# Second product four pairs behind the first, turns, lists and outputs in groups, W1 copied four pairs ahead

## The chip, the cores and the metric

One core of one Trainium2 chip runs the program. The time is device time in microseconds (us) of one execution, as the median of the runs. Beside it stands one execution taken by the hardware profiler, from which all rows come.

## The reference

Two transformer layers over 2048 tokens of width 128. Layer 0 is attention and a mixture of eight experts that choose tokens; layer 1 is attention with a latent and a mixture of 16 experts in which each token chooses four. Each half ends in a residual sum and a layer norm. The change touches the last mixture alone:

```python
diff = x[:, :, None, :] - keys
dist2 = jnp.sum(diff * diff, axis=-1)
logits = -dist2 + jnp.einsum('bld,ed->ble', x, rw) + rb
topv, topi = jax.lax.top_k(logits, TOP_K)
w = jax.nn.softmax(topv, axis=-1)
hidden = jax.nn.gelu(jnp.einsum('bld,efd->blef', x, w1) + b1, approximate=False)
exp_out = jnp.einsum('blef,edf->bled', hidden, w2) + b2
sel = jnp.take_along_axis(exp_out, topi[..., None], axis=2)
fused = jnp.sum(w[..., None] * sel, axis=2)
```

Experts are 128 to 512 to 128 wide, in float32. The kernel computes only the four chosen experts of each token.

## The kernel before

After layer 1's attention the 2048 x 4 choices are sorted by expert into 8192 slots, 64 tiles (`NJT[1]`) of 128 slots. A tile can hold slots of more than one expert; a *pair* is one tile with one expert, and there are 79 (`NPAIR`). Pair p works on the tile p less its expert's number, so it needs no tile beyond p. For each tile and pair the engines do this:

- **List** (TensorE `row_list_of`, L1259; VectorE `row_indicator`, L2093, and `row_listed`, L2101): which token stands in each slot. VectorE makes an indicator, TensorE multiplies it (two small fp16 products, L1265), VectorE turns the product into row numbers with a comparison and sum, a copy and a cast.
- **Gather** (GpSimd `row_gather`, L749, indirect DMA L757): fetches the 128 rows from DRAM into one of eight buffers (`XRING`). Tile t needs its list, and the buffer of tile t - 8 turned and owned.
- **Turn** (TensorE `row_turn`, L1269; ScalarE `row_in`, L1570): transposes the rows and copies them into a ring of 32 tiles. VectorE `row_owned` (L2111) reads gates and slot numbers from the same rows.
- **First product** (TensorE `pair_first`, L1276, line L1284): four products with a copy of W1 that ScalarE makes per pair (`expert_copied`, L1579). ScalarE applies gelu (`pair_hidden`, L1586, line L1592).
- **Second product** (TensorE `pair_second`, L1288, line L1294) and VectorE's sum of the gated result into a ring of 32 sums (`pair_sum`, L2139, line L2150).
- **Scatter** (GpSimd `row_scatter`, L760, indirect DMA L766): writes a tile's sums to DRAM. Tile t needs the sums of the pairs up to t + 15, and the scatter of tile t - 4 landed.

The order is written out by hand. TensorE's step p is `pair_first(p)`, then the turns `TURNS[p]`, the lists `LISTS[p]` and `pair_second(p - 2)` (`pair_steps`, L1299). Up to tile 31 the turns run 11 in 16 steps; later `turn_step` is min(t - 2, 21 + 11/8 of a step per tile), which gives step 61 for tile 63. ScalarE's step p is the row copies of `TURNS[p - 1]`, the gelu of pair p, then the W1 copy of pair p + 3 (L1596). VectorE follows in the same steps (L2153). GpSimd runs one loop (L822): gathers 0 to 31, then scatter t and gather t + 32 in turn, t from 0 to 63. Each engine works its list in order and waits in place on semaphores.

When all is scattered, SyncE brings the four choices back from DRAM as four slices (`choices_in`, L612), each once its tiles are scattered; VectorE sums them (`choices_summed`, L1998), adds the bias product (`gate_bias`, L1179, from `gateT`, L182), normalises, and the result goes out.

## Time and profile before

| | us |
|---|---|
| median of 3 runs | 649.38 |
| lowest and highest run | 646.65 and 649.55 |
| the profiled execution's own time | 648.5 |
| its span, first to last instruction | 646.7 |
| first product of pair 0 (from the span's start) | 449.6 |
| last second product ends, by the start of the next product | 621.2 |
| TensorE busy, share of the span | 515.1 (80%) |
| GpSimd busy, share of the span | 322.2 (50%) |

Times in rows count from the span's start. PE is TensorE, DVE is VectorE, ACT is ScalarE, POOL is GpSimd, SP is SyncE. A TensorE product of four parts is written as 8 records. In timelines the bracket names the idle time before an instruction and what ended it; "issue" is time in which the profile shows nothing waited for.

### The profile page before, as it was taken

Reading aid. Unit: us, or ns where it says so; the run is one execution under the profiler, and the core shown is the slowest. Engines: PE = TensorE matmul, PEld = TensorE weight load, DVE = VectorE, ACT = ScalarE, POOL = GpSimd, SP = SyncE. Lnnn points to the kernel's source line nnn. Section 1 sums busy time; section 2 is a strip of 40 time slices with the busy share of each in tenths; the row PEclk is TensorE's granted clock in tenths of the full one; section 3 lists DMA queues with packets and bytes.
Section 4 is the critical chain, followed back from the end, with each engine's and each line's share of the span. In section 5 each row is a group of like instructions: output and inputs, shape, how many; then the busy total and the mean of one; then the engine's idle time right before and its main releaser. Section 6 shows DMA issues by size and latency. Waiting matters only on the chain.

```text
span 646.7 us, 15939 instructions
## 1 busy us (share of the span) xinstructions
PE 515.1 (80%) x4812; PEld 359.5 (56%) x4812; DVE 446.8 (69%) x1659; ACT 405.9 (63%) x1051; POOL 322.2 (50%) x429
## 2 busy tenths in 40 slices
PE   5679999999212985489999999924799999999970
PEld 2224454445101975344555544522789999999970
DVE  5578888973675422857899996487588778843266
ACT  2048888884100654356989988231578788899944
POOL 3766666323002677562333334334365777777740
PEclk9559999999655898576999999655699999999985
DMA  6602170002100125346431000101112212221354
GB/s 192 175 2 83 39 232 2 2 1 50 21 2 13 41 48 107 125 126 189 120 94 48 2 3 2 49 17 42 38 48 57 57 57 61 58 62 56 95 192 127
DMA packets 54358, 44.23 MB, mean 68 GB/s; under 512 B 14995, under 2 KB 44835, under 8 KB 54150
## 3 DMA queue, kind: packets, MB, share of 16 engines
...
## 4 chain that ended last, share of the span: by engine, by line
PE 67%; DVE 13%; ACT 5%; issue 5%; DMA 4%; POOL 3%; SPq 3%; ACTq 0%; POOLq 0%; DVEq 0%
PE bank L1284 12%; PE bank L1294 11%; PE bank L879 10%; PE bank L862 7%; PE bank L844 5%; PE bank L896 3%; ACT prob L1406 2%; DVE passed L1878 2%; PE bank L1080 2%; PE bank L1092 1%; PE bank L920 1%; PE bank L904 1%; PE bank L1141 1%; POOL sum L744 1%; PE bank L1238 1%
## 5 line engine op out<-in xcount | busy, mean ns | idle before, releaser
L1696 DVE TENSOR_REDUCE mx<-bank 128x2 f32<-128x512 f32 x256 | 163.4, 686 | 36.7 <-PE bank L844 35.0
L1406 ACT ACTIVATE prob<-bank 128x512 f32<-128x512 f32 x256 | 142.1, 601 | 38.8 <-PE bank L862 34.0
L1592 ACT ACTIVATE queries<-bank,prob 128x128 f32<-128x128 f32 x316 | 90.1, 368 | 31.2 <-PE bank L1284 27.8
L1284 PE MATMUL bank<-keys,prob 128*128 x632 | 88.0, 284 | 4.9 <-ACT keys L1575 4.6
L1294 PE MATMUL bank<-W,queries 128*128 x632 | 87.0, 281 | 0.0
L1284 PEld LDWEIGHTS bank<-keys,prob 128*128 128x128 f32 x632 | 79.3, 197 | 7.3 <-issue 6.7
L879 PE MATMUL bank<-prob,augs 128*32 128x256 f32 x1024 | 80.7, 401 | 1.4 <-ACT prob L1406 1.4
L844 PE MATMUL bank<-keys,queries 32*128 32x256 f16 x512 | 77.8, 292 | 4.2 <-DVE mx L1696 2.0
L757 POOL DMA_INDIRECT prob<-xs,idx_g x64 | 61.5, 961 | 39.1 <-DVE idx_g L2109 17.6
L1294 PEld LDWEIGHTS bank<-W,queries 128*128 128x128 f32 x632 | 77.7, 194 | 0.9
L766 POOL DMA_INDIRECT parts<-augs,idx_s x64 | 62.7, 979 | 21.8 <-issue 9.5
L862 PE MATMUL bank<-QT,keys 32*128 32x256 f16 x512 | 68.2, 280 | 4.0 <-ACT prob L1406 2.6
L1583 ACT COPY prob<-W 128x516 f32 x79 | 50.1, 636 | 11.2 <-issue 11.2
L2150 DVE SCALAR_TENSOR_TENSOR augs<-bank,gcol,augs 128x128 f32 x79 | 27.7, 351 | 36.7 <-PE bank L1294 29.6
L676 POOL TENSOR_TENSOR augs<-vraw,ones 128x256 f32<-128x256 f32 x16 | 11.6, 725 | 81.1 <-PE bank L879 81.1
L862 PEld LDWEIGHTS bank<-QT,keys 32*128 32x128 f16 x512 | 20.6, 93 | 53.5 <-ACT prob L1406 32.7
...
L844 PEld LDWEIGHTS bank<-keys,queries 32*128 32x128 f16 x512 | 23.1, 94 | 29.3 <-DVE mx L1696 16.9
L2105 DVE TENSOR_SCALAR_CACHE_REDUCE hit<-bank,slot_at 128x128 f32<-128x128 f32 x64 | 26.4, 412 | 17.1 <-PE bank L1265 16.4
L879 PEld LDWEIGHTS bank<-prob,augs 128*32 128x32 f32 x1024 | 22.3, 110 | 26.6 <-issue 16.0
L687 POOL TENSOR_SCALAR mv<-mv 128x2 f32<-128x2 f32 (+2 forms) x10 | 3.5, 350 | 61.7 <-DVE mv L1760 53.2
L1549 ACT COPY rt<-bank 128x128 f32<-128x128 f32 x16 | 4.3, 267 | 42.5 <-PE bank L1233 42.5
...
## 6 DMA issues: line engine op xcount, KB each, us to landing
...
prob<-xs,idx_g POOLq DMA_INDIRECT x80, 2.6
...
```

What stands on the lines that cost most here:

```text
L757: nc.gpsimd.indirect_dma_start(xg[:, q, :], None, xs[1], bass.IndirectOffsetOnAxis(idx_g[:, t:t + 1], 0)).then_inc(fetched[q], 16)
L766: nc.gpsimd.indirect_dma_start(d["parts"], bass.IndirectOffsetOnAxis(idx_s[:, t:t + 1], 0), yo2[:, t % RING, :], None).then_inc(sent[t % 4 ...
L844: last = nc.tensor.matmul(bank[S1B[u % 2]][:, L * j:L * j + L], QT[par][rows, 2 * jp + j, P * qt:P * qt + P], keyT[par][rows, 2 * jp + j, ...
L862: last = nc.tensor.matmul(st_bank(b, v)[:, L * kt:L * kt + L], keyT[par][rows, j, P * kt:P * kt + P], QT2[rows, j, :], start=True, stop=True)
L879: last = nc.tensor.matmul(bank[OTB][HP * q:HP * q + HP, L * (j % 2):L * (j % 2) + L], vaug[par][:, kt, 4 * j + q, :], prob[:, (4 * j + q) ...
L1284: last = nc.tensor.matmul(bank[2 + p % 2][:, P * f:P * f + P], wc[:, p % 4, P * f:P * f + P], xsT2[:, bass.ds(at, 1), :], start=True, stop ...
L1294: last = nc.tensor.matmul(slot_bank(6, p), hid2[:, p % 4, f, :], W[:, bass.ds(e, 1), W2AT + P * f:W2AT + P * f + P], start=(f == 0), stop= ...
L1406: nc.scalar.activation(prob[:, v % 8, :, :], st_bank(b, v)[:, :], ACT.Exp, scale=SCALE).then_inc(exp_done, 1)
L1583: nc.scalar.copy(wc[:, p % 4, :], W[:, bass.ds(e, 1), 0:W2AT].rearrange("p a f -> p (a f)")).then_inc(w1_ready, 1)
L1592: last = nc.scalar.activation(hid2[:, p % 4, f, :], bank[2 + p % 2][:, P * f:P * f + P], ACT.Gelu, bias=wc[:, p % 4, WB + f:WB + f + 1])
L1696: nc.vector.tensor_reduce(m_at, bank[S1B[u % 2]][:, :].rearrange("p (j k) -> p j k", j=2), AX.X, ALU.max).then_inc(s1_used, 1)
L2150: nc.vector.scalar_tensor_tensor(out=at, in0=bank[6 + p % 2][:, 0:P].unsqueeze(1), scalar=gcol[:, p % 8:p % 8 + 1], in1=at, op0=ALU.mult, ...
```

## The change

The second product of pair p moves from step p + 2 to step p + 4. Turned tiles are grouped ({0}, {1}, {2,3}, {4,5}, {6,7}, then fours): one bank takes the four transposes, and ScalarE copies a group at once. From tile 32 on a group is turned at step t - 3 of its first tile t, so tiles 60 to 63 at step 57. Lists from tile 6 on go in threes through one bank, with one slot copy and one cast a group. Second products write four to a bank, two banks in turn; VectorE sums a group once all four are there, at step (last pair + 5). Hidden values have four banks and eight buffers (the other half lies in XT), W1 copies a ring of five, filled four ahead. `gateT` and the third slice move to other tiles, and the load of the third slice waits also for the first product of pair 62. GpSimd's loop is unchanged.

```diff
@@ -58,22 +58,30 @@
-def turn_step(t):
-
-    if t < RING:
-        return -1 if t == 0 else -((12 - 11 * t) // 16)
-    return min(t - 2, 21 - -(4 + 11 * (t - 31)) // 8)
-
-
-def list_step(t):
-
-    if t < 6:
-        return -1
-    return 2 * (t - 6) // 3 if t < RING else t - 14
-
-
-TURNS = {p: [t for t in range(NJT[1]) if turn_step(t) == p] for p in range(-1, NPAIR + 4)}
-LISTS = {p: [t for t in range(NJT[1]) if list_step(t) == p] for p in range(-1, NPAIR + 4)}
+TURN_GROUPS = [[0], [1], [2, 3], [4, 5], [6, 7]] + [list(range(t, t + 4)) for t in range(8, NJT[1], 4)]
+FIRST_LISTS, PER_LIST = 6, 3
+LIST_GROUPS = [list(range(t, min(t + PER_LIST, NJT[1]))) for t in range(FIRST_LISTS, NJT[1], PER_LIST)]
+OUT_GROUPS = [list(range(p, p + 4)) for p in range(0, 76, 4)] + [[76, 77], [78]]
+OUT_OF = {p: (g, i) for g, group in enumerate(OUT_GROUPS) for i, p in enumerate(group)}
+SKEW, HRING, HIDRING, WRING = 4, 4, 8, 5
+
+
+def turn_step(group):
+
+    t = group[0]
+    if t < 8:
+        return {0: -1, 1: 0, 2: 1, 4: 3, 6: 4}[t]
+    return -((1 - 11 * t) // 16) if t < RING else t - 3
+
+
+def list_step(g):
+
+    return 2 * g if g < 9 else 3 * g - 8
+
+
+TURNS = {p: [g for g in TURN_GROUPS if turn_step(g) == p] for p in range(-1, NPAIR)}
+LISTS = {p: [g for g in range(len(LIST_GROUPS)) if list_step(g) == p] for p in range(-1, NPAIR + SKEW + 2)}
+SUMS = {p: [g for g, group in enumerate(OUT_GROUPS) if group[-1] + SKEW + 1 == p] for p in range(NPAIR + SKEW + 1)}
...
-        gateT = keys[0:E1, 0:TOK]
...
-        cuts = np.cumsum([0, 4 * W2AT, XRING * (P + 2 * E1)])
+        cuts = np.cumsum([0, WRING * W2AT, XRING * (P + 2 * E1)])
         part = [flat[:, int(a):int(b)] for a, b in zip(cuts[:-1], cuts[1:])]
-        wc = part[0].rearrange("p (s f) -> p s f", s=4)
+        wc = part[0].rearrange("p (s f) -> p s f", s=WRING)
+        gateT = part[0][0:E1, 0:TOK]
...
-        hid2 = queries[:, :].rearrange("p (s f c) -> p s f c", s=4, f=NF)
+        hid2 = [h[:, :].rearrange("p (s f c) -> p s f c", s=4, f=NF)[:, s, :, :] for h in (queries, XT) for s in range(4)]
...
-        slice_of = [Y[:, :, :], XB[:, :, :], XT[:, :].rearrange("p (t c) -> p t c", c=P),
+        slice_of = [Y[:, :, :], XB[:, :, :], keys[:, 0:TOK].rearrange("p (t c) -> p t c", c=P),
                     keys[:, TOK:2 * TOK].rearrange("p (t c) -> p t c", c=P)]
...
-        ind = sb("ind", [P, 2, 2, P], F16)
-        hit = sb("hit", [P, 2, P])
-        tok = sb("tok", [P, 2, 1])
+        ind = sb("ind", [P, 2 * PER_LIST, 2, P], F16)
+        hit = xr[:, :, :].rearrange("p a l -> p (a l)")[:, 0:PER_LIST * P].rearrange("p (a l) -> p a l", l=P)
+        tok = sb("tok", [P, 2 * PER_LIST, 1])
...
+        def list_bank(t):
+
+            if t < FIRST_LISTS:
+                return bank[(1, 7)[t % 2]][:, 0:P + 2]
+            at = (P + 2) * ((t - FIRST_LISTS) % PER_LIST)
+            return bank[1][:, at:at + P + 2]
+
+        def out_bank(p):
+
+            g, i = OUT_OF[p]
+            return bank[6 + g % 2][:, P * i:P * i + P]
...
                     done = sp.value_load(n_slice[0:1, k:k + 1], min_val=16, max_val=4 * NJT[1])
                     for q in range(4):
                         sp.wait_ge(sent[q], done)
+                    if k == 2:
+                        sp.wait_ge(pair_h, NJT[1] - RING // 2 + E1 - 1)
...
             def row_list_of(t):
 
                 pe.wait_ge(row_ind, t + 1)
-                if t >= 2:
-                    pe.wait_ge(row_ready, t - 1)
                 for c in range(KT[1]):
-                    last = nc.tensor.matmul(bank[4 + t % 2][:, 0:P + 2], ind[:, t % 2, c, :], RH[:, c, :], start=(c == 0),
+                    last = nc.tensor.matmul(list_bank(t), ind[:, t % (2 * PER_LIST), c, :], RH[:, c, :], start=(c == 0),
                                             stop=(c == KT[1] - 1))
                 last.then_inc(row_list, 1)
 
-            def row_turn(t):
-
-                row_fetched(pe, t)
-                if t >= 2:
-                    pe.wait_ge(rows_in, t - 1)
-                nc.tensor.transpose(slot_bank(0, t), xg[:, t % XRING, 0:P], ident[:, :]).then_inc(row_turned, 1)
+            def row_lists_of(g):
+
+                pe.wait_ge(row_ready, LIST_GROUPS[g][0])
+                for t in LIST_GROUPS[g]:
+                    row_list_of(t)
+
+            def row_turns(group):
+
+                wait_for(pe, rows_in, group[0])
+                for i, t in enumerate(group):
+                    row_fetched(pe, t)
+                    nc.tensor.transpose(bank[0][:, P * i:P * i + P], xg[:, t % XRING, 0:P],
+                                        ident[:, :]).then_inc(row_turned, 1)
 
             def pair_first(e, p):
 
                 at = pair_slot(pe, e, p)
                 pe.wait_ge(rows_in, min(p + 1, NJT[1]))
                 pe.wait_ge(w1_ready, p + 1)
-                if p >= 2:
-                    pe.wait_ge(pair_gelu, p - 1)
+                if p >= HRING:
+                    pe.wait_ge(pair_gelu, p - HRING + 1)
                 for f in range(NF):
-                    last = nc.tensor.matmul(bank[2 + p % 2][:, P * f:P * f + P], wc[:, p % 4, P * f:P * f + P],
+                    last = nc.tensor.matmul(bank[2 + p % HRING][:, P * f:P * f + P], wc[:, p % WRING, P * f:P * f + P],
                                             xsT2[:, bass.ds(at, 1), :], start=True, stop=True)
                 last.then_inc(pair_h, 1)
 
             def pair_second(e, p):
 
                 pe.wait_ge(pair_gelu, p + 1)
-                if p >= 2:
-                    pe.wait_ge(pair_added, p - 1)
+                g, i = OUT_OF[p]
+                if i == 0 and g >= 2:
+                    pe.wait_ge(pair_added, OUT_GROUPS[g - 2][-1] + 1)
                 for f in range(NF):
-                    last = nc.tensor.matmul(slot_bank(6, p), hid2[:, p % 4, f, :],
+                    last = nc.tensor.matmul(out_bank(p), hid2[p % HIDRING][:, f, :],
                                             W[:, bass.ds(e, 1), W2AT + P * f:W2AT + P * f + P], start=(f == 0),
                                             stop=(f == NF - 1))
                 last.then_inc(pair_out, 1)
             def pair_steps():
 
-                for t in LISTS[-1]:
+                for t in range(FIRST_LISTS):
+                    if t >= 2:
+                        pe.wait_ge(row_ready, t - 1)
                     row_list_of(t)
                     if t == 1:
                         pair_experts()
                 words = pair_tables(pe, pe_words)
-                for t in TURNS[-1]:
-                    row_turn(t)
+                for group in TURNS[-1]:
+                    row_turns(group)
                 expert = {}
-                for p in range(NPAIR + 2):
+                for p in range(NPAIR + SKEW):
                     if p < NPAIR:
                         expert[p] = pair_expert(pe, words, p)
                         pair_first(expert[p], p)
-                    for t in TURNS[p]:
-                        row_turn(t)
-                    for t in LISTS[p]:
-                        row_list_of(t)
-                    if p >= 2:
-                        pair_second(expert.pop(p - 2), p - 2)
+                        for group in TURNS[p]:
+                            row_turns(group)
+                    for g in LISTS[p]:
+                        row_lists_of(g)
+                    if p >= SKEW:
+                        pair_second(expert.pop(p - SKEW), p - SKEW)
...
-            def row_in(t):
-
-                act.wait_ge(row_turned, t + 1)
+            def rows_copied(group):
+
+                t, n = group[0], len(group)
+                act.wait_ge(row_turned, group[-1] + 1)
                 if t >= RING:
-                    act.wait_ge(pair_h, t - RING + E1)
-                nc.scalar.copy(xsT2[:, t % RING, :], bank[t % 2][:, 0:P]).then_inc(rows_in, 1)
+                    act.wait_ge(pair_h, group[-1] - RING + E1)
+                nc.scalar.copy(xsT2[:, t % RING:t % RING + n, :],
+                               bank[0][:, 0:P * n].rearrange("p (t c) -> p t c", c=P)).then_inc(rows_in, n)
...
             def expert_copied(e, p):
 
-                if p >= 4:
-                    act.wait_ge(pair_gelu, p - 3)
-                nc.scalar.copy(wc[:, p % 4, :], W[:, bass.ds(e, 1), 0:W2AT].rearrange("p a f -> p (a f)")
+                if p >= WRING:
+                    act.wait_ge(pair_gelu, p - WRING + 1)
+                nc.scalar.copy(wc[:, p % WRING, :], W[:, bass.ds(e, 1), 0:W2AT].rearrange("p a f -> p (a f)")
                                ).then_inc(w1_ready, 1)
 
             def pair_hidden(p):
 
                 act.wait_ge(pair_h, p + 1)
-                if p >= 4:
-                    act.wait_ge(pair_out, p - 3)
+                if p >= HIDRING:
+                    act.wait_ge(pair_out, p - HIDRING + 1)
                 for f in range(NF):
-                    last = nc.scalar.activation(hid2[:, p % 4, f, :], bank[2 + p % 2][:, P * f:P * f + P], ACT.Gelu,
-                                                bias=wc[:, p % 4, WB + f:WB + f + 1])
+                    last = nc.scalar.activation(hid2[p % HIDRING][:, f, :], bank[2 + p % HRING][:, P * f:P * f + P], ACT.Gelu,
+                                                bias=wc[:, p % WRING, WB + f:WB + f + 1])
                 last.then_inc(pair_gelu, 1)
             def pair_steps():
 
                 words = pair_tables(act, act_words)
-                for p in range(3):
+                for p in range(WRING - 1):
                     expert_copied(pair_expert(act, words, p), p)
                 for p in range(NPAIR):
-                    for t in TURNS[p - 1]:
-                        row_in(t)
+                    for group in TURNS[p - 1]:
+                        rows_copied(group)
                     pair_hidden(p)
-                    if p + 3 < NPAIR:
-                        expert_copied(pair_expert(act, words, p + 3), p + 3)
+                    if p + WRING - 1 < NPAIR:
+                        expert_copied(pair_expert(act, words, p + WRING - 1), p + WRING - 1)
...
             def row_indicator(t):
 
-                if t >= 2:
-                    dve.wait_ge(row_list, t - 1)
+                if t >= 2 * PER_LIST:
...
+            def row_hits(t):
+
+                nc.vector.tensor_scalar(hit[:, t % PER_LIST, :], list_bank(t)[:, 0:P], slot_at[:, t:t + 1],
+                                        list_bank(t)[:, P:P + 1], ALU.is_le, ALU.add,
+                                        accum_out=tok[:, t % (2 * PER_LIST), :]).then_inc(lstep, 1)
...
+            def rows_listed(g):
+
+                t0, n = LIST_GROUPS[g][0], len(LIST_GROUPS[g])
+                dve.wait_ge(row_list, t0 + n)
+                if g == 0:
+                    dve.wait_ge(row_ready, t0)
+                for t in LIST_GROUPS[g]:
+                    row_hits(t)
+                ends_of = bank[1][:, 0:(P + 2) * n].rearrange("p (t c) -> p t c", c=P + 2)[:, :, P + 1]
+                nc.vector.tensor_copy(slot_expert[:, t0:t0 + n], ends_of).then_inc(lstep, 1)
+                dve.wait_ge(lstep, NJT[0] + 2 * FIRST_LISTS + (PER_LIST + 1) * g + n + 1)
+                at = t0 % (2 * PER_LIST)
+                nc.vector.tensor_copy(idx_g[:, t0:t0 + n], tok[:, at:at + n, 0]).then_inc(row_ready, n)
...
-            def pair_sum(s, p):
+            def pair_sum(s, p, g):
...
-                dve.wait_ge(pair_out, p + 1)
+                dve.wait_ge(pair_out, OUT_GROUPS[g][-1] + 1)
                 at = yo2[:, bass.ds(s, 1), :]
-                nc.vector.scalar_tensor_tensor(out=at, in0=bank[6 + p % 2][:, 0:P].unsqueeze(1), scalar=gcol[:, p % 8:p % 8 + 1],
+                nc.vector.scalar_tensor_tensor(out=at, in0=out_bank(p).unsqueeze(1), scalar=gcol[:, p % 8:p % 8 + 1],
...
             def pair_steps():
 
                 words = pair_tables(dve, dve_words)
-                for t in LISTS[0]:
+                for t in LIST_GROUPS[0]:
                     row_indicator(t)
-                for t in TURNS[-1]:
-                    row_owned(t)
-                for p in range(NPAIR + 2):
-                    for t in LISTS[p]:
-                        row_listed(t)
-                    for t in LISTS[p + 1]:
-                        row_indicator(t)
-                    for t in TURNS[p]:
+                for group in TURNS[-1]:
+                    for t in group:
                         row_owned(t)
+                for t in LIST_GROUPS[1]:
+                    row_indicator(t)
+                for p in range(NPAIR + SKEW + 1):
+                    for g in LISTS[p]:
+                        rows_listed(g)
+                        if g + 2 < len(LIST_GROUPS):
+                            for t in LIST_GROUPS[g + 2]:
+                                row_indicator(t)
+                    if p < NPAIR:
+                        for group in TURNS[p]:
+                            for t in group:
+                                row_owned(t)
                     if RING <= p + 1 < NJT[1]:
                         slot_cleared(p + 1)
-                    if p >= 2:
-                        e = pair_expert(dve, words, p - 2)
-                        s = pair_slot(dve, e, p - 2)
-                        pair_gated(e, s, p - 2)
-                        pair_sum(s, p - 2)
+                    for g in SUMS[p]:
+                        for n in OUT_GROUPS[g]:
+                            e = pair_expert(dve, words, n)
+                            s = pair_slot(dve, e, n)
+                            pair_gated(e, s, n)
+                            pair_sum(s, n, g)
```

## Rows read from the trace of the kernel before

**Rows 1.** By stretch: busy us (instructions) of PE, PEld, DVE, ACT, POOL; clock, DMA share, GB/s.

```profile
490.00:500.00 10.00, 10.00 (x88) 9.65 (x88) 8.39 (x49) 8.04 (x28) 6.30 (x7) 1.00 0.24 61
...
590.00:600.00 10.00, 10.00 (x92) 10.00 (x91) 2.56 (x11) 9.31 (x30) 7.61 (x8) 1.00 0.17 55
```

**Rows 2.** Timeline of GpSimd: start, duration, line, operation; scatters are L766, gathers L757.

```profile
500.63 1.00 POOL L766 DMA_INDIRECT parts<-augs,idx_s  x1 [0.93 <-DVE augs L2150]
...
503.51 1.00 POOL L766 DMA_INDIRECT parts<-augs,idx_s  x1 [0.30 <-issue]
...
582.19 0.97 POOL L757 DMA_INDIRECT prob<-xs,idx_g  x1 [0.30 <-issue]
...
605.15 0.97 POOL L766 DMA_INDIRECT parts<-augs,idx_s  x1 [0.30 <-issue]
606.43 0.96 POOL L766 DMA_INDIRECT parts<-augs,idx_s  x1 [0.30 <-issue]
...
624.36 0.97 POOL L766 DMA_INDIRECT parts<-augs,idx_s  x1 [0.32 <-issue]
```

**Rows 3.** Chain that ended last, in order of time: start, duration, engine, tile, line.

```profile
561.07 0.12 PE bank L1265 x2
561.19 0.94 PE bank L1294 x8
...
587.11 0.89 PE bank L1284 x8
588.01 0.11 PE bank L1274
588.12 0.89 PE bank L1294 x8
589.01 0.89 PE bank L1284 x8
...
617.60 0.89 PE bank L1284 x8
...
624.36 4.65 DMA parts<-augs,idx_s
...
632.83 0.70 DVE Y L2021
```

**Rows 4.** The gathers' line (L757): time from issue to landing.

```profile
DMA to landing us min/median/max: 2.5/2.5/2.6
```

**Rows 5.** Groups by form, ScalarE: a copy of 128x512 out of a bank.

```profile
L1485 ACT COPY queries<-bank 128x512 f32<-128x512 f32 x32 | 19.0, 594 | 3.2 <-PE bank L879 3.2
```

**Rows 6.** Timeline of the first steps of the pair stage, and of three later first products.

```profile
449.61 2.07 PE L1284 MATMUL bank<-keys,prob 128*128 x8 [0.75 <-ACT keys L1575]
...
451.72 1.14 ACT L1592 ACTIVATE queries<-bank,prob 128x128 f32<-128x128 f32 x4 [2.56 <-PE bank L1284]
...
452.73 0.64 ACT L1583 COPY prob<-W 128x516 f32 x1
...
453.24 0.29 ACT L1575 COPY keys<-bank 128x128 f32<-128x128 f32 x1
...
454.17 2.07 PE L1284 MATMUL bank<-keys,prob 128*128 x8 [1.84 <-ACT keys L1575]
...
463.25 1.15 PE L1284 MATMUL bank<-keys,prob 128*128 x8
...
465.42 1.06 PE L1284 MATMUL bank<-keys,prob 128*128 x8
...
499.05 1.06 PE L1284 MATMUL bank<-keys,prob 128*128 x8
```

**Rows 7.** Groups of VectorE from 465 to 500: count, busy us, mean ns, idle before.

```profile
L2150 DVE SCALAR_TENSOR_TENSOR augs<-bank,gcol,augs 128x128 f32 x15 | 5.3, 351 | 2.3 <-PE bank L1294 0.3
...
L2107 DVE COPY slot_expert<-bank 128x1 f32<-128x1 f32 x21 | 3.2, 154 | 0.0
```

**Rows 8.** By stretch, in the first layer's expert stage; columns as in the first group.

```profile
235.00:240.00 5.00, 3.54 (x30) 3.35 (x31) 0.45 (x5) 2.00 (x8) 4.09 (x4) 1.00 0.30 35
```

12 lines of the change are left out of this document (6 added, 6 removed).

## The prediction

> **What bounds the kernel now.** I read the busy time by stretch first, then GpSimd's timeline, then the chain of work that ended last, then the start of the pair stage. By stretch, TensorE looks like the bound: it is busy all of the time at the full granted clock, and VectorE's load falls once the lists are done [rows 1]. GpSimd's timeline shows a second bound. The first scatter starts at 500.63 and the last at 624.36 [rows 2]; between them lie 32 gathers and 62 scatters, so 95 starts follow the first in 123.73 us: 1.30 us each. One indirect transfer is some 0.97 us of busy time and the next starts 0.30 us behind it also when nothing is waited for, so GpSimd hardly rests in these 124 us. While gathers and scatters alternate, a tile costs a pair of them: from the scatter of tile 1 (503.51) to the gather of tile 63 (582.19) are 78.68 us for 30 pairs and one scatter, so 2.58 us a tile. TensorE's step costs 1.787 us bare (first products of pairs 62 and 78, 16 steps apart, at 589.01 and 617.60 [rows 3]), and about 2 us with a list and a turn. So in this stretch GpSimd is slower than TensorE, and TensorE keeps going only by its stock of gathered tiles. At the end the stock is nearly gone: tile 63 is issued at 582.19, lands 2.5 us later [rows 4] at 584.7, and is turned at 588.01 behind the first product of pair 61 [rows 3]: 3.3 us of slack. From the last turn, the rest of the steps run bare. The last scatter (624.36) starts the closing chain: its landing, the last slice, and the sum at 632.83, 8.47 us later [rows 3]; the rest of the span follows from there.
>
> So the end is set by two dates: when GpSimd's alternation starts (scatter 1, 503.51), and how many TensorE steps are left when tile 63 is there.
>
> **The change part by part.** *TensorE's work* stays: 79 first and 79 second products, 64 turns, 64 lists. Grouped lists save only the change-over: one list costs 0.12 itself and makes the second product behind it 0.05 longer (0.94 for 0.89) [rows 3]; a group of three is then about 0.41 instead of 0.51, an estimate from these rows.
>
> *ScalarE.* A copy of four turned tiles should cost what a 128x512 copy costs, 0.594 us [rows 5], for four of 0.29 [rows 6]: 0.6 us saved per group, on an engine that waits for TensorE; counted at nothing. Were ScalarE the bound it would be worth 14 x 0.6 = 8 us. W1 four ahead adds one more early copy of 0.64 us [rows 6], which ends before the first turned tile is there, and none later; nothing. Ring of five, hidden ring of eight, four hidden banks: they take waits on the gelu away that do not bind after the first steps; nothing.
>
> *VectorE* is busy 8.39 of 10 us in the list stretch [rows 1] at 2.39 us a step (first products of pairs 3 and 18, at 463.25 and 499.05 [rows 6]), so 2.0 us a step. The group drops two of three slot copies and two of three casts (0.154 each [rows 7]), some 0.3 us a step, so it no longer sets that pace. But sums now come four at once, some 0.6 us apart (a sum is 0.351, its gate copy and the step to the next come on top [rows 7]).
>
> *SyncE.* The third slice waits also for first product 62. Behind it in the queue stand the last slice and the outputs. That product is done over 20 us before the scatters that this load waits for anyway; nothing. Moving gateT and the slice into other tiles costs nothing either.
>
> *The start.* Pair 1 still waits for product 0, its gelu, a W1 copy and the row copy: 449.61 to 454.17, 4.56 us at half clock [rows 6]. Pair 2 does the same. Pair 3 needs no new copy, but pair 4 must wait for the copy of tiles 4 and 5, which stands behind the gelus of pairs 2 and 3: I get 465.4 for the first product of pair 4, where it is now (465.42 [rows 6]).
>
> *Steps 4 to 23.* 20 x 1.787 = 35.7; 26 turns x 0.11 = 2.9; nine list groups x 0.41 = 3.7; one wait for a fetched tile, about 0.8 (tile 23 at step 14, by the gathers' order). Together 43.1: second product 19 ends at 508.5. GpSimd's scatter 1 needs pairs 0 to 16 summed. Pair 16 is the first of the group 16 to 19, so nothing of it is summed before second product 19; VectorE adds some 0.7. **Scatter 1 at 509.2, against 503.51: 5.7 us later.** Scatter 0 should come at 506, behind the four sums of pairs 12 to 15, and GpSimd then waits for the next group. The bounds: 507 if the round trip of pair 4 is saved in full (465.42 less 463.25); 514 if the steps keep today's 2.39 us (465.4 + 20 x 2.39 + 0.7). I take 509.2, as the work list is nearest to it.
>
> *The alternation* is untouched: 78.7 us from scatter 1 to gather 63, so gather 63 at 587.9, landed at 590.4.
>
> *The turns.* Tiles 60 to 63 are turned as one group at step 57 (t - 3), and TensorE stands there until tile 63 has landed. Without waits it would be there at 508.5 + 33 x 1.787 + 0.9 + nine list groups (3.7) + seven turn groups (3.1) = 575.2. So TensorE waits about 15 us in all, spread over the groups from step 33 on: four tiles of GpSimd are 10.3 us, four steps 7.6 to 8. What is queued behind the waiting turn: the second products, hence the sums, and every later first product.
>
> *The end.* From 590.4: a turn 0.1, second product 0.9, steps 58 to 78 as 21 x 1.787 = 37.5, four second products alone, 3.6: TensorE ends at 632.5. Scatter 57 needs pair 72, which is summed only once second product 75 is done (632.5 - 2.7 = 629.8) plus 0.5: 630.3. By then GpSimd has done all before it (53 to 56 opened at 624). Seven scatters are left, six starts of 1.28 [rows 2]: **scatter 63 at 638.0, against 624.36: 13.6 us later**; half a microsecond more for the slices that load at that time. The chain behind scatter 63 keeps its length, as VectorE's other sums end ahead of the last slice also then.
>
> The sum: 648.5 us of the profiled execution (span 646.7) + 14.1 = 662.6. The median of the runs, 649.38, is 0.1% above the profiled one, so 663 against it.
>
> *A rule that speaks against the change.* TensorE waits within the stage as it has not done so far. In the first layer's expert stage it was busy 3.54 of 5 us and kept a granted clock of 1.00, the level of 2.4 GHz [rows 8]; by that row waits of some 2 us in every 10 cost no clock. The Trainium skill (TensorE: Matmul & The Clock Gate, "HAM oscillation") says that a loop with a DMA wait in each turn can send the clock back to the lower level at every turn. By that rule the sum would be that of the half-clock rival below; the row disagrees with it.
>
> **The rivals.**
> (a) *The turns do not hold TensorE*, only the late scatter 1 counts. For it: three of a group's four tiles are there early. Against: the products of the next pairs are queued behind the turn of the last. Price: 5.7 us, then 655.
> (b) *The front is quicker and the end moves forward.* Place: pairs 1 to 4, whose first products could stop waiting for gelu and copy in turn. Price at the most: three round trips of 4.56 less 2.07 (the product itself), 7.5 us, so scatter 1 at 501.7. With the turns holding, the end is still 6 us late; if they do not hold, it decides: from scatter 1 before 503.51 on it is a gain, at most 1.8 us, 647.5, so not slower. Against it: the row copy of pair 1 stands behind gelu 0 as now.
> (c) *The list steps keep their pace*, VectorE bursting four sums while lists wait: scatter 1 at 514, 5 us more, 668.
> (d) *Half clock after each wait*, which the kept clock speaks against [rows 8]: a product takes 2.07 there [rows 6], four steps some 15 us, over GpSimd's 10.3; eight groups x 5 = 40 us more, about 700.
> (e) *The change does nothing to the end*, if gathers ran on ahead of scatters; the order of the loop excludes it, as gather t+32 follows scatter t.
>
> **How the numbers follow.** Forecast 0.73, (a) 0.07, (c) 0.11, (d) 0.02, (b) 0.04, (e) 0.03; of (b) I give half to a gain above half a percent, should more stalls fall away than I priced. Own range of the forecast: 659 to 668, from scatter 1 at 507 to 512 and 0 to 1.5 us of slower landings. The wanted range takes (a) and (c) in, each with a microsecond or two: 654 to 670. Half a percent, 3.2 us, is about what a measurement of this kernel can tell. Slower by more: 0.73 + 0.07 + 0.11 + 0.02 = 0.93; within: 0.02 + 0.03 = 0.05; faster: 0.02.
>
> **What would show it.** GpSimd's first scatter near 506 and its second near 509, with some 2 us idle between; still 1.28 to 1.30 us from start to start; gather 63 near 588. TensorE idle at the turns some 15 us in all, released by the fetch, in waits of 2 to 3 us from step 33 on, clock 1.00 throughout. The last product near 632.5, the last seven scatters back to back from 630, the last at 638. It is wrong if scatter 1 comes before 504, if the turns show no wait on fetches, or if GpSimd's pace changes.

## The result, and the profile after

| | us |
|---|---|
| after, median of 10 runs (lowest, highest) | 669.85 (661.63, 672.82) |
| before, median of 10 runs beside them | 648.9 (643.08, 655.03) |
| ratio, with its 95% interval | 1.0295 (1.0241 to 1.035) |
| the profiled execution of after: its time, its span | 664.42, 662.6 |

The change costs 3%. The ratio compares the means of the runs without the slowest, two of after (672.16 and 672.82) and one of before (655.03), in which the machine was in a slower state. The median after, 669.85, lies at the upper edge of the stated 654 to 670. The code ahead of the pair stage is the same in both kernels, but its time differs from one execution to the next: the first product of pair 0 starts at 444.57 in the profile of after and at 449.61 in that of before [rows 6], so spans cannot be compared to a microsecond. I therefore compare the *stage*: from the first product of pair 0 to the start of the last scatter. Before it takes 624.36 - 449.61 = 174.75 us [rows 2, 6], after 640.97 - 444.57 = 196.40: **21.65 us more**. Behind the last scatter follow 21.6 us, before 22.3. That the profiled time is within 2 us of the forecast sum is in part luck: that execution had reached pair 0 5.0 us sooner.

The stage falls into three parts, called front, alternation and end below, and GpSimd's timeline shows all of them. Rows of after: start, duration, line (scatters are L788, gathers L779), and in the bracket the idle time before and what ended it.

```profile
504.89 1.00 POOL L788 DMA_INDIRECT parts<-augs,idx_s  x1 [9.69 <-DVE augs L2201]
506.19 0.97 POOL L779 DMA_INDIRECT prob<-xs,idx_g  x1 [0.30 <-issue]
507.80 1.00 POOL L788 DMA_INDIRECT parts<-augs,idx_s  x1 [0.63 <-issue]
...
586.36 0.97 POOL L779 DMA_INDIRECT prob<-xs,idx_g  x1 [0.30 <-issue]
...
632.40 0.97 POOL L788 DMA_INDIRECT parts<-augs,idx_s  x1 [1.47 <-DMA parts<-augs,idx_s]
...
638.10 1.29 POOL L788 DMA_INDIRECT parts<-augs,idx_s  x1 [0.91 <-DVE augs L2201]
...
640.97 0.97 POOL L788 DMA_INDIRECT parts<-augs,idx_s  x1 [0.30 <-issue]
```

GpSimd rests 9.69 us before scatter 0, where before it rested 0.93 [rows 2]; then it alternates as before; at the end it rests again, for sums and for a landing. From the first product of pair 0 counted, in us:

| part | before | after | more | forecast |
|---|---|---|---|---|
| to scatter 1 | 53.90 | 63.23 | 9.33 | 5.7 |
| scatter 1 to gather 63 | 78.68 | 78.56 | -0.12 | 0 |
| gather 63 to the last scatter | 42.17 | 54.61 | 12.44 | 7.9 and 0.5 |

TensorE pays for the turns. Its waits by line in after, from 499 to 605 (us in all, times, the longest):

```profile
PE bank L1300 <- DMA prob<-xs,idx_g: 14.1, 8, 2.6
```

And the last of them, in TensorE's timeline of after (L1300 is the turn, L1311 the first product, L1322 the second):

```profile
586.25 0.52 PE L1300 MATMUL bank<-ident,prob 128*128 128x128 f32 x3
589.40 0.33 PE L1300 MATMUL bank<-ident,prob 128*128 128x128 f32 x1 [2.63 <-DMA prob<-xs,idx_g]
589.56 1.10 PE L1322 MATMUL bank<-W,XT 128*128 x8
590.73 1.70 PE L1311 MATMUL bank<-keys,prob 128*128 x8
592.22 1.91 PE L1322 MATMUL bank<-W,XT 128*128 x8
593.93 1.36 PE L1311 MATMUL bank<-keys,prob 128*128 x8
595.13 1.06 PE L1322 MATMUL bank<-W,XT 128*128 x8
596.02 1.06 PE L1311 MATMUL bank<-keys,prob 128*128 x8
...
634.97 1.58 PE L1322 MATMUL bank<-W,XT 128*128 x8 [2.15 <-DVE augs L2201]
```

Three transposes of the last group are done at once, the fourth stands 2.63 us for its fetch, and the products behind it run at up to twice their bare time until 595. The last second product then waits 2.15 us for a bank whose sums VectorE has not read.

### The profile page after: what moved, and what is told of

Its sections match the earlier page's. It is cut to its first block, busy times and chain, and to the rows that moved or that the text cites. A ratio compares the mean times of both kernels' runs of the same rounds, so it can differ in the third digit from the quotient of the medians.

```text
span 662.6 us, 15679 instructions
## 1 busy us (share of the span) xinstructions
PE 511.4 (77%) x4812; PEld 358.9 (54%) x4812; DVE 438.7 (66%) x1583; ACT 404.5 (61%) x1006; POOL 322.6 (49%) x429
## 4 chain that ended last, share of the span: by engine, by line
PE 59%; DVE 15%; DMA 7%; issue 6%; ACT 5%; POOL 3%; SPq 3%; DVEq 1%; POOLq 0%; ACTq 0%
PE bank L1311 9%; PE bank L901 9%; PE bank L1322 9%; PE bank L884 6%; PE bank L866 5%; DMA prob<-xs,idx_g 4%; PE bank L918 2%; DVE passed L1910 2%; ACT prob L1436 2%; PE bank L1102 2%; PE bank L1260 2%; PE bank L942 2%; PE bank L1114 1%; PE bank L926 1%; DMA sum<-rt,idx_s 1%
## 5 line engine op out<-in xcount | busy, mean ns | idle before, releaser
L1311 PE MATMUL bank<-keys,prob 128*128 x632 | 88.8, 286 | 7.1 <-ACT keys L1606 7.0
L1311 PEld LDWEIGHTS bank<-keys,prob 128*128 128x128 f32 x632 | 80.8, 200 | 9.2 <-issue 8.8
L788 POOL DMA_INDIRECT parts<-augs,idx_s x64 | 63.0, 985 | 42.9 <-DVE augs L2201 25.7
L779 POOL DMA_INDIRECT prob<-xs,idx_g x64 | 61.6, 962 | 39.3 <-issue 16.4
L901 PE MATMUL bank<-prob,augs 128*32 128x256 f32 x1024 | 78.3, 391 | 1.4 <-ACT prob L1436 1.4
L1624 ACT ACTIVATE queries<-bank,prob 128x128 f32<-128x128 f32 x160 | 45.8, 368 | 22.6 <-PE bank L1311 19.5
L1624 ACT ACTIVATE XT<-bank,prob 128x128 f32<-128x128 f32 x156 | 44.6, 368 | 19.0 <-PE bank L1311 14.6
L1322 PE MATMUL bank<-W,XT 128*128 x312 | 43.1, 283 | 2.2 <-DVE augs L2201 2.2
L1322 PE MATMUL bank<-W,queries 128*128 x320 | 43.6, 281 | 0.0
L2136 DVE TENSOR_SCALAR_CACHE_REDUCE xr<-bank,slot_at 128x128 f32<-128x128 f32 x64 | 23.6, 413 | 26.5 <-PE bank L1285 26.5
L1322 PEld LDWEIGHTS bank<-W,XT 128*128 128x128 f32 x312 | 39.1, 197 | 2.3 <-issue 2.3
L1322 PEld LDWEIGHTS bank<-W,queries 128*128 128x128 f32 x320 | 39.7, 195 | 0.0
```

Of the source, the lines that this page charges most:

```text
L779: nc.gpsimd.indirect_dma_start(xg[:, q, :], None, xs[1], bass.IndirectOffsetOnAxis(idx_g[:, t:t + 1], 0)).then_inc(fetched[q], 16)
L788: nc.gpsimd.indirect_dma_start(d["parts"], bass.IndirectOffsetOnAxis(idx_s[:, t:t + 1], 0), yo2[:, t % RING, :], None).then_inc(sent[t % 4 ...
L901: last = nc.tensor.matmul(bank[OTB][HP * q:HP * q + HP, L * (j % 2):L * (j % 2) + L], vaug[par][:, kt, 4 * j + q, :], prob[:, (4 * j + q) ...
L1311: last = nc.tensor.matmul(bank[2 + p % HRING][:, P * f:P * f + P], wc[:, p % WRING, P * f:P * f + P], xsT2[:, bass.ds(at, 1), :], start=Tr ...
L1322: last = nc.tensor.matmul(out_bank(p), hid2[p % HIDRING][:, f, :], W[:, bass.ds(e, 1), W2AT + P * f:W2AT + P * f + P], start=(f == 0), sto ...
L1624: last = nc.scalar.activation(hid2[p % HIDRING][:, f, :], bank[2 + p % HRING][:, P * f:P * f + P], ACT.Gelu, bias=wc[:, p % WRING, WB + f: ...
```

## The experiments

All start from the kernel after and undo or move one thing, or several together. The theory: the end is set by scatter 1 (outputs in fours and a skew of four make it late) and by the steps left behind tile 63 (a group turned at t - 3 makes them more). The rivals in general: the lists, the W1 ring or VectorE's order cost the time. e1 to e5, e7 and e10 to e13 had two timed runs each, so their ratios are wide and the stage carries the reading; e6 and e9 had ten. Each ratio is taken against runs of before made beside it. Behind each row of parts stands one profile: kernels with the same code up to scatter 1 differ there by up to 1.7 us (after and e11 63.23, e1 61.55; e3 60.16, e7 58.85), so smaller differences of the stage show nothing. All times count from the first product of pair 0.

| kernel | scatter 1 | to gather 63 | to last scatter | stage | ratio to before |
|---|---|---|---|---|---|
| before | 53.90 | 78.68 | 42.17 | 174.75 | |
| after | 63.23 | 78.56 | 54.61 | 196.40 | 1.0295 |
| e1 turns at t - 1 | 61.55 | 78.56 | 50.67 | 190.78 | 1.0138 |
| e2 single late turns | 69.03 | 85.83 | 46.19 | 201.05 | 1.0279 |
| e3 outputs single | 60.16 | 78.36 | 49.71 | 188.23 | 1.0114 |
| e4 skew two | 64.89 | 78.34 | 50.51 | 193.74 | 1.0162 |
| e5 four gathers ahead | 63.20 | 72.44 | 54.46 | 190.10 | 1.0347 |
| e6 all three undone | 54.03 | 78.39 | 41.86 | 174.28 | 0.9987 |
| e7 e1 and e3 | 58.85 | 80.49 | 48.14 | 187.48 | 1.0175 |
| e9 e6, three gathers ahead | 59.96 | 70.71 | 46.05 | 176.72 | 1.0007 |
| e10 sums ahead of lists | 65.27 | 78.40 | 52.85 | 196.52 | 1.0392 |
| e11 last outputs single | 63.23 | 78.47 | 50.58 | 192.28 | 1.0331 |
| e12 e3 and e4 | 53.88 | 79.95 | 46.12 | 179.95 | 1.0111 |
| e13 e3 and single late turns | 59.64 | 78.44 | 42.86 | 180.94 | 1.0163 |

**e1: the late turns at t - 1.**

```diff
-    return -((1 - 11 * t) // 16) if t < RING else t - 3
+    return -((1 - 11 * t) // 16) if t < RING else t - 1
```

> One number changed: from tile 32 on a group is turned at step t - 1 of its first tile, not t - 3. I compare the stage from the first product of pair 0 to the start of the last scatter: 174.75 us before, 196.40 with the change. If the end is set by how many TensorE steps lie behind tile 63's arrival, the last turn moves from step 57 to 59, two bare steps of 1.79 fewer lie behind it, and the stage takes about 192.8; TensorE's idle time at the turns falls from 15 us to about 11, the first two scatters and the last gather stay (60.3, 63.2 and 141.8 us after the first product). If the turns do not hold TensorE (rival a), nothing moves: 196.4. If the clock that falls after a long wait is what costs (rival d), the waits stay 2 to 3 us long and so does the loss: 196 or, with waits a little shorter, 194.

Gather 63 to the last scatter came 3.94 us shorter, about the two steps expected. The other 1.68 us of the gain are an earlier scatter 1, which this edit cannot move, as the steps up to 28 are unchanged: the clock of the first steps, shown below. But TensorE's waits changed their kind (e1, 505 to 610):

```profile
PE bank L1311 <- ACT keys L1606: 7.2, 6, 1.5
PE bank L1300 <- DMA prob<-xs,idx_g: 3.1, 3, 1.8
```

So the step of the turn does set the steps left; a turn that late makes the next first product wait for ScalarE's copy of the rows instead.

**e2: the turns from tile 32 on single, at the steps of before.**

```diff
-TURN_GROUPS = [[0], [1], [2, 3], [4, 5], [6, 7]] + [list(range(t, t + 4)) for t in range(8, NJT[1], 4)]
+TURN_GROUPS = ([[0], [1], [2, 3], [4, 5], [6, 7]] + [list(range(t, t + 4)) for t in range(8, RING, 4)]
+               + [[t] for t in range(RING, NJT[1])])
...
-SKEW, HRING, HIDRING, WRING = 4, 4, 8, 5
+SKEW, HRING, HIDRING, WRING = 4, 3, 8, 5
...
-    return -((1 - 11 * t) // 16) if t < RING else t - 3
+    return -((1 - 11 * t) // 16) if t < RING else min(t - 2, 21 - -(4 + 11 * (t - 31)) // 8)
```

> The turns from tile 32 on one by one again, at the steps of the kernel before (tile 63 at step 61), in two banks, so the hidden ring has three banks for four; all else as in the changed kernel. By steps left behind tile 63: four fewer than now, 7.2 us, so a stage of about 189; with the loss of clock after the last wait gone as well (some 2 us), 187. Scatter 1 and gather 63 stay at 63.2 and 141.8 us after the first product. If the turns do not hold TensorE, 196.4. If the three hidden banks bind, it is slower than 189 and ScalarE's gelus show it.

The end is 8.4 us shorter, as a late single turn should make it, but the front lost more: scatter 1 came 5.8 us later still. TensorE's timeline of e2 (L1305 is the turn there) and then GpSimd's:

```profile
510.79 0.45 PE L1305 MATMUL bank<-ident,prob 128*128 128x128 f32 x1 [4.30 <-DMA prob<-xs,idx_g]
```

```profile
506.65 1.00 POOL L793 DMA_INDIRECT parts<-augs,idx_s  x1 [9.74 <-DVE augs L2206]
507.96 0.97 POOL L784 DMA_INDIRECT prob<-xs,idx_g  x1 [0.30 <-issue]
514.41 0.99 POOL L793 DMA_INDIRECT parts<-augs,idx_s  x1 [5.48 <-DVE augs L2206]
```

The turn of tile 32 stands at step 23, and its gather stands in GpSimd's queue behind scatter 0, which is late by the outputs in fours. Behind the waiting turn stands the second product that scatter 1 needs. The turns of before are good only with the scatters of before. I had not seen this coupling. The alternation took 7 us more as well, and GpSimd rested in two places of it, ahead of scatters 5 and 9:

```profile
530.23 0.98 POOL L793 DMA_INDIRECT parts<-augs,idx_s  x1 [5.83 <-issue]
...
542.46 0.98 POOL L793 DMA_INDIRECT parts<-augs,idx_s  x1 [2.27 <-PE bank L1305]
```

The brackets do not name what ended these rests. By the program, scatter 5 needs the sum of pair 20 and scatter 9 that of pair 24, the first pairs of groups of four; these sums ended at 529.42 and 541.65, each 0.81 us ahead of its scatter, the distance from sum to scatter that scatter 1 shows here too (0.82). So both scatters waited for a group of four sums.

**e3: every output alone, summed in its own step.**

```diff
-OUT_GROUPS = [list(range(p, p + 4)) for p in range(0, 76, 4)] + [[76, 77], [78]]
+OUT_GROUPS = [[p] for p in range(NPAIR)]
...
-SUMS = {p: [g for g, group in enumerate(OUT_GROUPS) if group[-1] + SKEW + 1 == p] for p in range(NPAIR + SKEW + 1)}
+SUMS = {p: [g for g, group in enumerate(OUT_GROUPS) if group[-1] + SKEW == p] for p in range(NPAIR + SKEW + 1)}
```

> Outputs one by one again: each second product has a bank of its own turn (two banks) and is summed in the same step, nothing else changed (second product still four behind). If the group of four sums is what holds scatters back, scatter 0 comes about 3.5 us sooner (56.5 us after the first product, now 60.3), scatter 1 follows at once (59.5, now 63.2), so gather 63 comes 3.7 sooner, and at the end scatters 57 to 63 are no longer let go in a burst: from gather 63 to the last scatter 47 us for 54.6. Stage about 185. If the skew alone delays the first scatters, scatter 1 stays near 62 and only the end gains: about 189. If sums one by one cost VectorE more than they free, no gain: 196.

8.2 us of 21.65 come back: 3.1 at scatter 1, 4.9 at the end. A stage of about 185 was expected; scatter 1 came near the 59.5 forecast, but the end took 49.71 for 47. TensorE's fetch waits fell to 7.7 us.

**e4: skew two, groups kept.**

```diff
-SKEW, HRING, HIDRING, WRING = 4, 4, 8, 5
+SKEW, HRING, HIDRING, WRING = 2, 4, 8, 5
```

> The second product two pairs behind the first again, all groups kept. By my count scatter 0 and scatter 1 come two steps sooner, 3.6 to 4 us, gather 63 with them, and two second products fewer stand alone at the end, 1.8 us: stage about 190.7. If VectorE's queue, not the skew, sets the first sums, scatter 1 moves by under 1.5 us and the stage is 193 to 194.

Only 2.7 us, the second case of the expectation. Scatter 0 came 2.8 us sooner, yet scatter 1 came 1.7 later. GpSimd's timeline of e4, then VectorE's in front of that scatter:

```profile
510.47 1.00 POOL L788 DMA_INDIRECT parts<-augs,idx_s  x1 [5.07 <-DVE augs L2201]
```

```profile
506.68 0.42 DVE L2136 TENSOR_SCALAR_CACHE_REDUCE xr<-bank,slot_at 128x128 f32<-128x128 f32 x1 [1.06 <-PE bank L1285]
...
509.30 0.35 DVE L2201 SCALAR_TENSOR_TENSOR augs<-bank,gcol,augs 128x128 f32 x1
```

Second product 19 was done at 505.24, by the start of the next product. But in VectorE's queue the list group of the same step stands ahead of the four sums; it waits 1.06 us for TensorE's lists, its six indicators follow, and the sum of pair 16 starts only at 509.30. A shorter skew is worth little while outputs are in fours.

**e5: four more gathers ahead of scatter 0** (tile t + 36 follows scatter t).

```diff
-            for t in range(RING):
+            for t in range(RING + 4):
                 row_gather(t)
             for t in range(NJT[1]):
                 row_scatter(t)
-                if t + RING < NJT[1]:
-                    row_gather(t + RING)
+                if t + RING + 4 < NJT[1]:
+                    row_gather(t + RING + 4)
```

> The changed kernel with GpSimd's loop alone altered: tiles 0 to 35 are gathered before scatter 0 (now 0 to 31), then scatter t and gather t + 36. In the changed kernel GpSimd rests 9.7 us ahead of scatter 0, so four gathers fit there at no cost. If late tiles hold TensorE at the turns, gather 63 comes eight transfers sooner, 10.3 us (131.5 us after the first product of pair 0, now 141.8), TensorE's 15 us of waits at the turns fall to about 6, and the stage from the first product to the last scatter falls by 10 to 13: 183 to 186 for 196.4. If the turns do not hold TensorE and GpSimd's own chain is all there is, only the four transfers moved count: 191. If scatter 0 and the sums set the end, nothing: 196.

GpSimd's rest before scatter 0 is filled and gather 63 comes 6.2 us sooner, and so does the last scatter (6.3): the end does follow tile 63. That is less than expected, for GpSimd's timeline of e5 has a new rest:

```profile
533.71 0.97 POOL L779 DMA_INDIRECT prob<-xs,idx_g  x1 [4.57 <-DVE rt L2166]
```

This gather waits for a buffer whose rows VectorE has yet to read (`row_owned`): tiles that run four further ahead meet the ring of eight. At the turns 7.4 us of waits stayed. The stage, 190.10, is near the 191 of the second case, but not for its reason: the turns still held TensorE, in six waits.

**e6: outputs single, skew two, late turns single** (the edits of e2, e3 and e4 together; lists in threes, the grouped turns up to tile 31, and W1 four ahead in a ring of five stay).

> Skew, outputs and the turns from tile 32 on as in the kernel before (second product two behind, one output and one sum at a time, turns one by one at the old steps); what is left of the change are lists in threes, the early turns in groups, W1 four ahead in a ring of five, three hidden banks, eight hidden buffers. If the loss is in the three parts undone, the stage from first product to last scatter is back at the 174.75 us of before, within 2, and the time within 0.5%. If lists in threes or grouped early turns cost something (rows come to GpSimd in bursts), scatter 0 comes later than the 51.0 us of before, by 2 to 4, and the stage is 177 to 179.

Stage 174.28 against 174.75, ratio 0.9987 (0.9943 to 1.0031), and TensorE shows no wait in the whole alternation. The three edits carry all the loss; what is left of the change costs and gains nothing that can be measured beside them.

**e7: e1 and e3 together.**

> Outputs and sums one by one and the late turn groups two steps later, both at once; skew four and all the rest as in the changed kernel. Apart they took 8.2 and 5.6 us off a stage of 196.4, 1.7 of the latter from an earlier scatter 0 that both share. If they act on different parts (first scatters and the last burst; steps left behind tile 63), the sum of both: 184 to 185. If both only shorten the same wait, 188.

No better than e3 alone: of 187.48 against 188.23 the gain is at scatter 1, where both have the same code, and behind it e7 is 0.6 us longer. All the waits have become those for the row copy (e7, 505 to 610):

```profile
PE bank L1311 <- ACT keys L1606: 10.8, 8, 1.5
```

A group of four turned one step ahead of its first use serialises transpose, copy and product; the gains of e1 and e3 do not add.

**e9: e6 with three gathers more ahead of scatter 0** (as in e5, with 3 for 4), to see whether the stock of tiles can beat the kernel before.

> As the kernel with skew, outputs and late turns undone, and GpSimd gathers tiles 0 to 34 before scatter 0. If GpSimd rests ahead of scatter 0 as long as three gathers take (3.8 us) the last scatter comes up to 3.8 us sooner than without, and TensorE is never short of tiles: stage 171 to 173, the time 0.3 to 0.6% under the kernel before. If GpSimd has no such rest there, three gathers delay scatter 0 by as much as they save: no difference to the same kernel without it.

No: scatter 0 came at 57.38, 5.9 us later than in e6, as the extra gathers, 32 to 34, now stand ahead of it and gather 33 waits for its list. GpSimd's timeline of e9 (L784 is the gather), then VectorE's (L2165 is the cast that ends a group of lists):

```profile
501.13 0.94 POOL L784 DMA_INDIRECT prob<-xs,idx_g  x1 [2.70 <-PE bank L1305]
```

```profile
500.08 0.17 DVE L2165 CAST idx_g<-tok 128x3 int32<-128x3 f32 x1
```

The bracket names a turn, but the cast of the lists of tiles 33 to 35 ended at 500.25, 0.88 us ahead of the gather, and the first gather of every other group of lists that GpSimd rests for in e9 stands 0.88 us behind its cast as well. Before scatter 0 there was no long rest to fill, unlike in e5. Gather 63 came 1.75 us sooner, the end 2.4 later. Ratio 1.0007 (0.9965 to 1.0049).

**e10: VectorE sums one step earlier and ahead of its lists.**

```diff
-SUMS = {p: [g for g, group in enumerate(OUT_GROUPS) if group[-1] + SKEW + 1 == p] for p in range(NPAIR + SKEW + 1)}
+SUMS = {p: [g for g, group in enumerate(OUT_GROUPS) if group[-1] + SKEW == p] for p in range(NPAIR + SKEW + 1)}
...
                 for p in range(NPAIR + SKEW + 1):
+                    for g in SUMS[p]:
+                        for n in OUT_GROUPS[g]:
...
+                            pair_sum(s, n, g)
                     for g in LISTS[p]:
                         rows_listed(g)
```

> VectorE alone altered: it sums a group one step sooner and ahead of the lists and gates of that step. In the changed kernel the sums of pairs 12 to 15 begin 3.5 us behind their last product, because a list group, its indicators and four gate products stand ahead of them. If VectorE's order is what makes scatters 0 and 1 later than I had counted, scatter 0 comes 3 to 4 us sooner (57 us after the first product, now 60.3) and scatter 1 1.5 to 2 sooner (61.4, now 63.2), and the stage is about 194.5 for 196.4. If the lists that now stand behind the sums hold gathers and turns back, it is the same or slower: 196 to 199.

Nothing: 196.52. GpSimd's timeline of e10 says why:

```profile
503.17 0.94 POOL L779 DMA_INDIRECT prob<-xs,idx_g  x1 [2.21 <-DVE idx_g L2160]
...
509.70 1.00 POOL L788 DMA_INDIRECT parts<-augs,idx_s  x1 [4.34 <-DVE augs L2201]
...
515.90 1.00 POOL L788 DMA_INDIRECT parts<-augs,idx_s  x1 [3.92 <-DVE augs L2201]
```

The lists that now stand behind four sums hold up the last gathers (gather 31 comes 4.1 us later), and those stand ahead of scatter 0. VectorE's order only moves the rest from one scatter to a gather and the next scatter.

**e11: outputs in fours to pair 63, single from 64.**

```diff
-OUT_GROUPS = [list(range(p, p + 4)) for p in range(0, 76, 4)] + [[76, 77], [78]]
+OUT_GROUPS = [list(range(p, p + 4)) for p in range(0, 64, 4)] + [[p] for p in range(64, NPAIR)]
```

> Outputs in fours up to pair 63, one by one from pair 64 on; nothing else. If the last burst of sums and scatters costs what the trace suggests (scatters 57 to 63 let go by the group 72 to 75, and second product 78 waiting 2.2 us for that group's sums), the first two scatters and gather 63 stay at 60.3, 63.2 and 141.8 us, and from gather 63 to the last scatter 49 to 50 us pass for 54.6: stage about 192. If the end is set by TensorE's products alone, that part stays at 54 and the stage at 196.

The front is that of after to a hundredth (63.23), the end 4.0 us shorter. Part of these is the clock, which stayed at 1.00 here (see below).

**e12: e3 and e4 together** (outputs single, skew two; the grouped late turns stay).

> Outputs and sums one by one and the second product two behind, turns still in late groups at t - 3. By my count the first scatters come two steps before those of the kernel with single outputs alone (57.6, so 54), gather 63 near 135, and behind it 2.6 for the landing, 39 of steps and two second products, 43.5 in all, with up to 2 of slower clock: stage 178.5 to 180.5, TensorE still waiting 4 to 5 us at the turns. If the skew does not matter once outputs are single, 188. If turns in groups cost nothing by themselves, 174 to 175, as with all three undone.

The front is back in full: GpSimd's timeline of e12 has its first two scatters where before has them, counted from pair 0 (51.31 and 53.88).

```profile
500.70 1.00 POOL L788 DMA_INDIRECT parts<-augs,idx_s  x1 [0.47 <-issue]
...
503.27 1.00 POOL L788 DMA_INDIRECT parts<-augs,idx_s  x1 [0.30 <-issue]
```

What is left, 179.95 - 174.28 = 5.7 us against e6, is the price of turning four tiles at t - 3, with outputs and skew as before: 4.3 of it at the end, and 1.6 in the alternation, where gather 40 waits 1.85 us until VectorE has read the rows of tile 32, whose buffer it takes.

**e13: e3 with single late turns at t - 2** (the groups and ring of e2; skew four stays).

```diff
-    return -((1 - 11 * t) // 16) if t < RING else t - 3
+    return -((1 - 11 * t) // 16) if t < RING else t - 2
```

> Outputs and sums one by one, the turns from tile 32 on one by one at step t - 2 (tile 63 at step 61), three hidden banks; the second product still four behind. Scatter 1 as with single outputs alone (60.2), gather 63 at 138.5, and behind the turn of tile 63 four steps fewer: stage 180 for 188.2, hardly any wait at the turns. If the steps behind tile 63 do not count, 188; if the late single turns only move TensorE's wait to the row copies, 184 to 186.

The end is that of before (42.86), the waits are 1.3 us, and scatter 1 is 5.7 us late: the price of a skew of four, by the front alone. Some 1.6 of it are the clock, an estimate from after and e1 (below). From 17.5 to 20 us behind pair 0's first product the granted clock was 0.50 in e13 and 1.00 in e6; it was 0.50 there in eight of the nine profiles with a skew of four, and in none of the five with a skew of two. Against e6 the stage is 6.7 us longer.

**The steps from after to e6.** Outputs single: 196.40 to 188.23, so 8.2 us. Then skew two: to 179.95, 8.3. Then single late turns: to 174.28, 5.7. By the other way, turns before skew, the last two are 7.3 and 6.7. The sizes depend on the order, the sum doesn't. The late single turns of e13 stand at t - 2, those of e6 at the steps of before, so that last step is not the skew alone.

## Why the prediction was right or wrong

**Right: direction and mechanism.** Scatter 1 late, GpSimd's pace unchanged (78.56 against the 78.7 forecast), and more TensorE steps behind tile 63. The waits at the turns, forecast at some 15 us from step 33 on, came to 14.1 us in eight. Rival (a), that turns do not hold TensorE, is out by that row; (e) by the stage. Rival (b) did not come: pair 4's first product was 460.12 - 444.57 = 15.55 us behind pair 0's, where 15.8 was forecast. e6, e12 and e13 show that outputs, skew and late turns are the cause, and that lists and the W1 ring, counted at nothing, are worth nothing here. Pair 4's date agrees with the ScalarE terms of the start, in part by luck: pair 1's first product took 1.15 us, for 2.07 forecast.

**Wrong in size: 14.1 us forecast, 21.65 measured in the stage.** Two terms were short.

*Scatter 1: 5.7 forecast, 9.33 measured.* Two steps failed, the sum of steps 4 to 23 and "VectorE adds some 0.7". TensorE's timeline of after shows the first products of pairs 4 and 24:

```profile
460.12 1.15 PE L1311 MATMUL bank<-keys,prob 128*128 x8 [2.19 <-ACT keys L1606]
...
505.46 1.06 PE L1311 MATMUL bank<-keys,prob 128*128 x8
```

Second product 19 ended at 505.46, 45.3 us behind pair 4's first product, for 43.1: products still ran at low clock in steps 4 and 5 (the first product of pair 5 started 3.55 us behind that of pair 4, about 2.4 by its parts). e1, whose code is the same up to step 28, kept its clock there. The same stretch behind pair 0 in after and then in e1, columns as in [rows 1]:

```profile
460.00:465.00 5.00, 4.88 (x31) 4.88 (x32) 2.75 (x17) 1.93 (x6) 1.76 (x3) 0.66 0.14 40
```

```profile
465.88:470.88 5.00, 4.89 (x46) 4.88 (x47) 2.92 (x17) 3.22 (x11) 1.99 (x3) 1.00 0.15 39
```

From the first product of pair 4 to that of pair 6 passed 5.91 us in after and 4.29 in e1, so 1.6 of the 2.2 us too little are the clock, and e1 had scatter 1 1.68 us sooner. Then scatter 1 came at 507.80, 2.34 us behind second product 19, for 0.7. VectorE's timeline of after, in front of it:

```profile
500.73 0.15 DVE L2188 COPY gcol<-rt 128x1 f32 x1 [0.22 <-issue]
501.03 0.35 DVE L2201 SCALAR_TENSOR_TENSOR augs<-bank,gcol,augs 128x128 f32 x1
501.63 0.15 DVE L2188 COPY gcol<-rt 128x1 f32 x1 [0.25 <-issue]
501.93 0.35 DVE L2201 SCALAR_TENSOR_TENSOR augs<-bank,gcol,augs 128x128 f32 x1
...
503.72 0.35 DVE L2201 SCALAR_TENSOR_TENSOR augs<-bank,gcol,augs 128x128 f32 x1
503.99 0.41 DVE L2136 TENSOR_SCALAR_CACHE_REDUCE xr<-bank,slot_at 128x128 f32<-128x128 f32 x1
...
505.33 1.09 DVE L2130 TENSOR_SCALAR ind<-slot_in,lom 128x128 f16<-128x128 f16 x6
506.34 0.14 DVE L2188 COPY gcol<-rt 128x1 f32 x1
506.62 0.35 DVE L2201 SCALAR_TENSOR_TENSOR augs<-bank,gcol,augs 128x128 f32 x1
```

Sums follow one another at 0.90 us (501.03, 501.93), not at the 0.6 forecast: a gate copy of 0.15 and a sum of 0.35, with 0.25 of issue ahead of the copy and 0.15 between the two. Four of them, and then a list group of three with its six indicators (503.99 to 506.4), stand ahead of the sum that scatter 1 needs, though second product 19 was done at 505.46. Of the 2.34 us, 0.9 pass until that sum's gate copy starts (506.34), 0.6 are copy and sum (to 506.97), and 0.8 lie between the end of the sum and the start of the scatter. The last the prediction had at nothing; scatter 0 stands 0.82 us behind its sum too, in after (504.07, 504.89) as in before (499.81, 500.63). And scatter 0, at 60.32 for the 56.4 forecast, would by itself have held scatter 1 until 507.5. I had costed VectorE by its busy share and not by what is queued ahead of one given sum. Rival (c), list steps that keep their pace and so 5 us more, had the right engine but the wrong form: TensorE's steps did not keep their 2.39 us (2.27, the lost clock included), VectorE's queue was late at two dates, those of scatters 0 and 1.

*The end: 7.9 and 0.5 forecast, 12.44 measured.* Tile 63 took 2.99 us to land, for 2.5, by the chain of after that ended last (start, duration):

```profile
586.36 2.99 DMA prob<-xs,idx_g
```

Then the step "clock 1.00 throughout" failed, at one of the turns. By stretch, after: busy us (instructions) of PE, PEld, DVE, ACT, POOL; clock, DMA share, GB/s:

```profile
575.00:580.00 5.00, 2.99 (x26) 2.64 (x24) 2.51 (x14) 3.51 (x10) 3.78 (x5) 1.00 0.21 61
580.00:585.00 5.00, 5.00 (x45) 5.00 (x46) 0.62 (x3) 3.64 (x12) 3.85 (x4) 1.00 0.21 59
585.00:590.00 5.00, 2.37 (x21) 2.13 (x20) 2.31 (x11) 3.17 (x11) 3.93 (x4) 1.00 0.21 61
590.00:595.00 5.00, 4.93 (x29) 4.74 (x29) 0.53 (x5) 2.04 (x6) 2.91 (x3) 0.66 0.18 56
```

Seven waits of up to 2.12 us left the clock at its 2.4 GHz level; behind the eighth, of 2.63 us, it was at 1.2 GHz for most of the next stretch (0.66), and the two steps from 590.73 to 596.02 took 5.29 us for 2 x 1.787: 1.7 us, and 0.3 in the product before. So rival (d) was true for one wait of eight, and cost 2 us and not 40. The Trainium skill (TensorE: Matmul & The Clock Gate, "HAM oscillation"), which warned of each turn of the loop, agrees with the trace at that one wait of the eight and at no other. The row on which the kept clock was forecast [rows 8] holds shorter waits, in TensorE's timeline of before, and so said nothing of waits of 2 us and more:

```profile
235.65 0.33 PE L1233 MATMUL bank<-ident,prob 128*128 128x128 f32 x1 [0.80 <-DMA prob<-xs,idx_g]
...
238.81 0.33 PE L1233 MATMUL bank<-ident,prob 128*128 128x128 f32 x1 [0.81 <-DMA prob<-xs,idx_g]
```

The other 2 us are the tail. Scatter 57 needs the sum of pair 72, which waits for second product 75 (done at 631.04); it started 1.36 us behind that product, for 0.5 forecast. From scatter 57 to 63 then passed 8.57 us, for 7.7. The sums of pairs 72 and 76 in VectorE's timeline of after, and the time that scatter 57 took to land:

```profile
631.27 0.35 DVE L2201 SCALAR_TENSOR_TENSOR augs<-bank,gcol,augs 128x128 f32 x1 [2.85 <-PE bank L1322]
...
635.26 0.35 DVE L2201 SCALAR_TENSOR_TENSOR augs<-bank,gcol,augs 128x128 f32 x1 [0.15 <-DVE gcol L2188]
```

```profile
DMA to landing us min/median/max: 4.9/4.9/4.9
```

A scatter waits for a sum and for the landing of the scatter four before it, and the brackets of GpSimd's rows above name the wrong one both times. Scatter 57 (632.40) stands 0.78 us behind its sum, and the landing of scatter 53 was long past (630.63). Scatter 61 (638.10) had its sum 2.49 us before; it stands 0.81 us behind the landing of scatter 57 (637.29). The 2.15 us for which the last second product waits for a bank cost nothing: the sum of pair 78 ended at 637.35, and scatter 63, which needs it, started at 640.97 behind two others. The clock fell again behind that wait (0.66 from 635 to 640), off the path. In e11 pair 72 is summed without waiting for product 75, and the clock stayed at 1.00 by chance, for its edit acts only behind the last turn; its end came within half a microsecond of the forecast 50.1 (50.58).
